# Both weightings of a pair moved into one run at the opening of the next step (second attention of a four-layer graph network)

**Profile.** The page is one execution under the profiler, slowest core; times in us unless marked ns, Lnnn a source line. Parts: engine busy times, 40 slices in busy tenths (PEclk is TensorE's granted clock), DMA queues, the critical chain, the costliest instruction groups (busy, mean ns, idle before and its releaser), DMA issues. The chain is left out here.

```text
span 2474.7 us, 71970 instructions
## 1 busy us (share of the span) xinstructions
PE 2435.3 (98%) x20544; PEld 2301.0 (93%) x20544; DVE 2270.0 (92%) x8796; ACT 1670.1 (67%) x5713; POOL 826.3 (33%) x1515
## 2 busy tenths in 40 slices
PE   8999999989999999999999999999999989999998
PEld 7999999989999999999999999989999989999997
DVE  6999888879998888999999899999999989999998
ACT  6999888974444444555655588877887765555555
POOL 1221221211111111343333355555555543343334
PEclk9999999999999999999999999999999999999999
DMA  6333333334233232534434432223322224434432
GB/s 148 74 78 85 85 83 73 79 81 113 66 68 71 62 74 70 148 90 101 102 89 106 107 98 64 64 64 78 72 64 64 73 59 95 106 92 99 105 89 80
DMA packets 636300, 211.73 MB, mean 86 GB/s; under 512 B 513008, under 2 KB 636144, under 8 KB 636144
## 3 DMA queue, kind: packets, MB, share of 16 engines
q1 hardware_dynamic: 636144, 210.19, 35.0%
HBM read 147.20 MB, written 62.91 MB: 85 GB/s over the span
## 5 line engine op out<-in xcount | busy, mean ns | idle before, releaser
L775 ACT ACTIVATE prob<-score,neg_max 128x128 f32<-128x128 f32 x1536 | 596.2, 394 | 75.3 <-DVE neg_max L1065 74.9
L626 PE MATMUL bank<-w_hi,xT_hi 128*128 128x384 f32 x1728 | 598.6, 346 | 0.0
L626 PE MATMUL bank<-w_hi,xT_lo 128*128 128x384 f32 x1728 | 582.2, 337 | 0.0
L626 PE MATMUL bank<-w_lo,xT_hi 128*128 128x384 f32 x1728 | 582.0, 337 | 0.0
L626 PEld LDWEIGHTS bank<-w_lo,xT_hi 128*128 128x128 f32 x1728 | 325.7, 188 | 0.0
L626 PEld LDWEIGHTS bank<-w_hi,xT_hi 128*128 128x128 f32 x1728 | 325.2, 188 | 0.0
L626 PEld LDWEIGHTS bank<-w_hi,xT_lo 128*128 128x128 f32 x1728 | 324.8, 188 | 0.0
L775 ACT ACTIVATION_READ_ACCUMULATOR prob<-score,neg_max 128x1 f32 x1536 | 295.5, 192 | 0.0
L882 ACT ACTIVATE side_hi<-score 128x384 fp32r<-128x384 f32 x192 | 101.0, 526 | 210.8 <-DVE score L1353 210.8
L430 PE MATMUL bank<-xT_hi,w_hi 128*128 128x256 f32 x1152 | 212.7, 293 | 10.8 <-ACT w_hi L696 8.4
L492 PE MATMUL bank<-ident,prob 128*128 128x128 f32 x1536 | 200.4, 277 | 7.6 <-POOL prob L1491 3.9
(11 more groups left out here) (125 smaller groups left out, 6262.0 us busy)
## 6 DMA issues: line engine op xcount, KB each, us to landing
between<-y_out SPq DMA_DIRECT2D x256, 192.0 KB, 1.9
x_in<-between SPq DMA_DIRECT2D x512, 96.0 KB, 2.9
x_res<-between SPq DMA_DIRECT2D x96, 384.0 KB, 3.3
adj_in<-in_adj SPq DMA_DIRECT2D x160, 128.0 KB, 3.0
x_in<-in_x SPq DMA_DIRECT2D x128, 96.0 KB, 3.1
x_res<-in_x SPq DMA_DIRECT2D x32, 384.0 KB, 3.4
out_dram<-y_out SPq DMA_DIRECT2D x64, 192.0 KB, 1.9
w_raw<-in_L_gnn_Wk SPq DMA_DIRECT2D x2, 576.0 KB, 5.5
```

The source lines that it names most:

```text
L626: last = nc.tensor.matmul(dst, xT[a][:, c, g * N:(g + 1) * N], w[b][:, weight, c, :], start=x == 0, stop=x == len(steps) - 1)
L775: last = nc.scalar.activation(prob[g][:, r, m, :], score[g][:, r, m, :], ACT.Exp, bias=neg_max[g][:, hd:hd + 1], scale=-1.0, accum_out=p_s ...
```

**Old kernel.**

- median of 3 runs: 2476.91 us (2476.07 to 2478.56)
- the profiled execution: 2476.47 us, span 2474.7 us, granted clock 0.996
- TensorE busy in the span: 2435.3 us (98%)
- VectorE, ScalarE, GpSimd busy: 2270.0 us (92%), 1670.1 us (67%), 826.3 us (33%)
- second attention: about 1425 to 2036 us of the span
- one step of it: 19.25 us (L1474, once in each step, starts at 1428.8 us the first time and at 2025.7 us the 32nd: 596.9 / 31)

**Computes.**

```python
def _L2_gnn_ref(x, spatial_encoding, edge_encoding, Wq, Wk, Wv, bv, Wo, bo):
    NUM_HEADS = 12                      # HEAD = 32
    scale = jnp.asarray(HIDDEN, x.dtype) ** (-0.5)
    q = (x @ Wq.T).reshape(b, n, NUM_HEADS, HEAD)
    k = (x @ Wk.T).reshape(b, n, NUM_HEADS, HEAD)
    v = (x @ Wv.T + bv).reshape(b, n, NUM_HEADS, HEAD)
    bias = (spatial_encoding + edge_encoding)[:, None]      # both are adj
    scores = jnp.einsum('bqhd,bkhd->bhqk', q, k) * scale + bias
    row_nonzero = jnp.any(scores != 0, axis=-1, keepdims=True)
    scores = jnp.where(row_nonzero, scores, -jnp.inf)
    p = jax.nn.softmax(scores, axis=-1)
    p = jnp.nan_to_num(p)
    out = jnp.einsum('bhqk,bkhd->bqhd', p, v).reshape(b, n, h)
    return out @ Wo.T + bo
...
x = _layernorm(x + _L2_gnn_ref(x, adj, adj, L2_gnn_Wq, ..., L2_gnn_bo), axis=-1)
```

**Change tried.** In the second attention TensorE now weighs both graphs of a pair one after the other at the opening of the next step, ahead of scores 0 of that step, and mixes both there, between the first part of q and the rest of it; before, graph 0 was weighed ahead of the transposes of graph 1 and mixed behind them, in its own step. ScalarE makes the last exponentials of graph 1 ahead of the copies of the transposes of graph 0, and copies the weighting of graph 0 at the opening of the next step. VectorE makes both low halves at the opening of the step, the residual of graph 0 ahead of the take-over of scores 1, and the statistics, means and scalings of both graphs together, behind the last scaling of the probabilities. GpSimd makes both row factors one after the other, ahead of the low half of the new rows. The splitting of weights on ScalarE moves from the end of the step to its opening. The first attention keeps its order inside the steps; its last row work is in another order.

```diff
--- before.py
+++ after.py
@@ -546,15 +546,13 @@
                         q_of_high()
                     if main:
                         if not is_first(i):
-                            if ph["masked"]:
-                                weigh_values(I - 1, R0 - 2, o, 0)
+                            weigh_values(I - 1, R0 - 2, o, 0, isinstance(i, int) and i == 1)
                             weigh_values(I - 1, R0 - 2, o, 1)
                         scores(I, s, 0, is_first(i))
                     if opening and not (main and ph["masked"]):
                         q_of_high()
                     if main and not is_first(i):
-                        if ph["masked"]:
-                            mix_heads(I - 1, 0)
+                        mix_heads(I - 1, 0)
                         mix_heads(I - 1, 1)
                     if opening:
                         pe.wait_ge(xT_lo_ready, i + 2 + P0)
@@ -589,17 +587,15 @@
                         if opening:
                             opening_v(J, o, 1)
                         if main:
-                            weigh_values(I, R0, s, 0, is_first(i))
                             transpose_prob(I, 1, range(R))
                             if is_first(i):
                                 await_weight(3)
-                            mix_heads(I, 0)
 
                 step(-1, 1, main=False)
                 run_pairs(pe, step)
-                for g in range(0 if ph["masked"] else 1, 2):
+                for g in range(2):
                     weigh_values(PAIRS * (k + 1) - 1, 2 * (PAIRS * (ph["r"] + 1) - 1), 1, g)
-                for g in range(0 if ph["masked"] else 1, 2):
+                for g in range(2):
                     mix_heads(PAIRS * (k + 1) - 1, g)
 
             def convolution(ph):
@@ -795,9 +791,8 @@
                     I, J, o = i + PAIRS * k, i + 1 + PAIRS * k, 1 - s
                     opening = not is_last(i)
                     closing = main and not is_first(i)
-                    if closing and ph["masked"]:
+                    if closing:
                         copy_att(I - 1, 0)
-                    if closing:
                         copy_att(I - 1, 1)
                     if main and opening and ph["masked"]:
                         rows_high(*rows_of(ph, i + 2), s)
@@ -806,7 +801,7 @@
                     if not main and p == 0:
                         split_weights(0, range(C * len(ph["weights"])))
                         act.wait_ge(bq_ready, 1)
-                    if main and ph["masked"]:
+                    if main:
                         split_weights(p + 1, split_here(p + 1, i))
                     if main:
                         exps(I, 0, (0,))
@@ -843,19 +838,18 @@
                         rows_high(ph, 1, 1)
                     if main:
                         exps(I, 1, (2,))
-                        copy_probT(I, 0)
+                        if ph["masked"]:
+                            copy_probT(I, 0)
                         exps(I, 1, (3,))
                         if not ph["masked"]:
-                            split_weights(p + 1, split_here(p + 1, i))
-                            copy_att(I, 0)
+                            copy_probT(I, 0)
                         copy_probT(I, 1)
                         if opening and not ph["masked"]:
                             rows_high(*rows_of(ph, i + 2), s)
 
                 step(-1, 1, main=False)
                 run_pairs(act, step, PAIRS)
-                if ph["masked"]:
-                    copy_att(PAIRS * (k + 1) - 1, 0)
+                copy_att(PAIRS * (k + 1) - 1, 0)
                 copy_att(PAIRS * (k + 1) - 1, 1)
 
             def convolution(ph):
@@ -1120,11 +1114,11 @@
                     n, R0 = 2 * I + g, i + PAIRS * ph["r"]
                     dve.wait_ge(mixed_in_psum, n + 1)
                     dve.wait_ge(res_loaded[s], slot_count(R0, s))
+                    hold(dve, result_ready, 2 * (i - 1 + PAIRS * ph["p"]) + g + 1)
                     sums = PAIR_BANKS[g][:, 0:D]
                     if ph["masked"]:
 
                         dve.wait_ge(rcp_ready, 2 * (n + 1))
-                        hold(dve, result_ready, 2 * (i - 1 + PAIRS * ph["p"]) + g + 1)
                         nc.vector.tensor_tensor(
                             y[g][:, :].rearrange("p (m r d) -> p m r d", m=C, r=R), sums.rearrange("p (m r d) -> p m r d", m=C, r=R),
                             p_rcp[g][:, :].rearrange("p (r m) -> p m r", m=C).unsqueeze(3).to_broadcast([128, C, R, HD]),
@@ -1187,16 +1181,15 @@
                                 normalise(ph, i - 1, g)
                     else:
                         if closing:
+                            att_low(I - 1, 0)
                             att_low(I - 1, 1)
-                        take_scores(I, s, 0, 0)
-                        take_scores(I, s, 0, 1)
-                        if closing:
-                            normalise(ph, i - 1, 0)
-                        take_scores(I, s, 0, 2)
-                        take_scores(I, s, 0, 3)
+                        for r in range(R):
+                            take_scores(I, s, 0, r)
                         gate_rows(i, I, 0)
                         softmax_rcp(i, I, 0, 0)
                         prepare(p + 1, i, 1)
+                        if closing:
+                            residual(i - 1, I - 1, o, 0)
                         take_scores(I, s, 1, 0)
                         take_scores(I, s, 1, 1)
                         softmax_rcp(i, I, 0, 1)
@@ -1209,39 +1202,32 @@
                         if opening:
                             opening_v(J, o, 0)
                         copy_probT_rest(I)
-                        if closing:
-                            row_stats(ph, i - 1, 1)
                         softmax_rcp(i, I, 1, 1)
                         scale_last_half(i)
-                        att_low(I, 0)
                         if opening:
                             opening_v(J, o, 1)
                         if closing:
-                            row_mean(ph, i - 1, 1)
+                            row_stats(ph, i - 1, 0)
+                            row_stats(ph, i - 1, 1)
+                            for g in range(2):
+                                row_mean(ph, i - 1, g)
                         if opening:
                             transpose_rows(*rows_of(ph, i + 2), s)
                         if closing:
-                            normalise(ph, i - 1, 1)
-                        residual(i, I, s, 0)
-                        row_stats(ph, i, 0)
-                        row_mean(ph, i, 0)
+                            for g in range(2):
+                                normalise(ph, i - 1, g)
 
                 step(-1, 1, main=False)
                 run_pairs(dve, step, PAIRS)
-                if not ph["masked"]:
-                    att_low(PAIRS * (k + 1) - 1, 1)
-                if ph["masked"]:
-                    residual(PAIRS - 1, PAIRS * (k + 1) - 1, 1, 0)
-                    row_stats(ph, PAIRS - 1, 0)
-                    row_mean(ph, PAIRS - 1, 0)
-                else:
-                    normalise(ph, PAIRS - 1, 0)
-                residual(PAIRS - 1, PAIRS * (k + 1) - 1, 1, 1)
-                row_stats(ph, PAIRS - 1, 1)
-                row_mean(ph, PAIRS - 1, 1)
-                if ph["masked"]:
-                    normalise(ph, PAIRS - 1, 0)
-                normalise(ph, PAIRS - 1, 1)
+                for g in range(2):
+                    if not ph["masked"]:
+                        att_low(PAIRS * (k + 1) - 1, g)
+                for g in range(2):
+                    residual(PAIRS - 1, PAIRS * (k + 1) - 1, 1, g)
+                    row_stats(ph, PAIRS - 1, g)
+                    row_mean(ph, PAIRS - 1, g)
+                for g in range(2):
+                    normalise(ph, PAIRS - 1, g)
 
             def sum_context(ph, i, g):
                 n = 2 * (i + PAIRS * ph["k"]) + g
@@ -1500,11 +1486,10 @@
                             add_bo(i, s)
                             scale_prob(i, I, 1)
                             if not is_first(i):
-                                make_rstd(ph, i - 1, 1)
+                                for g in range(2):
+                                    make_rstd(ph, i - 1, g)
                     if not is_last(i):
                         rows_low(*rows_of(ph, i + 2), s)
-                    if main and not ph["masked"]:
-                        make_rstd(ph, i, 0)
                     if main and ph["masked"] and not is_first(i):
                         for g in range(2):
                             make_rstd(ph, i - 1, g)
@@ -1554,7 +1539,7 @@
 
                 before = PHASES[ph["p"] - 1]
                 if before["kind"] == "attention":
-                    for g in range(0 if before["masked"] else 1, 2):
+                    for g in range(2):
                         make_rstd(before, PAIRS - 1, g)
                 run_pairs(pool, step)
```

**After the run.** The kernel now needs 0.71% more time.

The changed kernel takes 2493.3 us (median of 4 runs, 2491.24 to 2500.79) against 2476.6 us before: 16.7 us or 0.7% slower, ratio 1.0071 with a 95% interval of 1.0058 to 1.0084. The profiled execution has a span of 2489.5 us at a granted clock of 0.996, as before.

The account below looks back on a forecast made before the run. The prediction took TensorE as the bound, VectorE close behind, and a VectorE-TensorE loop of 12.9 + 6.8 = 19.7 us against 19.25 us, 14 us over 31 steps. It forecast 2489 us, 0.5% slower, range 2467 to 2499 us.

Parts of the forecast that it names:

- Slower, by a loop from low half 0 over both mixings: Second attention: VectorE-TensorE loop over both mixings and scores 1 grows to 19.7 us against 19.25 us; 0.55 for slower.
- VectorE's part is 12.9 us, with 0.4 us of waiting for the factors, and the cast of the new rows ahead of the copies: VectorE's stretch from take-over of scores 1 to the last low half, 13.47 us before, would take 12.9 us.
- TensorE gains about 0.23 us per step from saved turns: TensorE in the second attention: one 0.25 us turn into a weighting disappears, about 0.23 us per step, 7 us in all.
- The term: Longer VectorE-TensorE loop in the second attention: 12.9 + 6.8 = 19.7 us against 19.25 us, 0.45 us more per step.
- its own sum of 14 us: Second attention: 0.45 us more in each of 31 steps from the longer loop, 14 us.
- VectorE's order may close up better, 2470 us: Rival: low half 0 ready when TensorE needs it, only saved turns left, 2470 us; 0.27 for faster by over 0.2%.

Follow-up runs that it names:

- the run with the scalings beside GpSimd: Against the changed kernel, VectorE's new rows transposed ahead of the statistics, both row scalings behind the next step's low halves: 2497.2 us, ratio 1.0080 to the kernel before.

**Why the prediction was right, and where its steps were off.**

**The main cause.** The changed kernel is 16.7 us slower (2493.3 against 2476.6 us) because TensorE, which sets the pace of the second attention, now waits at the opening of each step for two things that VectorE's new list makes late: the transposed new rows, whose high half the first part of q reads, and low half 0 (the low half of the weighted values of graph 0), which mixing 0 (the product with Wo for graph 0) reads. VectorE now makes the statistics and means of both graphs ahead of the transposing (1730.93 to 1732.14 us in the timeline of a typical step, 1.2 us), and both scalings, the second 0.45 us late for GpSimd's factor, ahead of the low halves. With the rows transposed ahead of the statistics and the scalings moved behind the take-over of scores 0 of the next step (where VectorE reads them from TensorE's banks), and nothing else changed, the kernel took 2477.6 us, ratio to the kernel before 1.0007 (0.9997 to 1.0016): 15.7 of the 16.7 us were back. This run shows that the place of VectorE's work is the cause; it does not part the share of the rows from that of the scalings. It also ends an overlap of the scaling with GpSimd's low half of the new rows, which takes 2.08 us in the changed kernel in place of 1.83 us, but that is not what TensorE waits for: GpSimd ends at 1736.16 us and TensorE reads its result at 1738.25 us.

**The step as a sum.** Measured from start to start of TensorE's groups, a typical step is 19.73 - 19.17 = 0.56 us longer. The opening costs 0.46 us: 0.29 us ahead of the first part of q, 0.06 us ahead of mixing 0 and 0.11 us within the mixings (3.23 us, against 3.12 us in the run with VectorE's work moved). The last transposes and the two weightings cost 0.38 us more (3.26 against 2.88 us). The saved turns give 0.28 us back: 0.19 us at the mixings (3.12 us in one run, 1.75 + 1.56 us apart) and 0.09 us behind the last part of v (1.65 us from its start to the transposes, against 1.74 us to weighting 0).

**"Slower, by a loop from low half 0 over both mixings": the direction was right, the loop was closed at the wrong place.** The prediction said that both mixings now stand between low half 0 and scores 1, that VectorE would wait for scores 1, and that the loop would be 19.7 us long. The typical step is 19.73 us, mixing 0 does start 0.06 us behind low half 0, and VectorE's wait for scores 1 is 1.29 us, "over 1 us" as forecast. But with mixing 1 moved behind scores 1, which takes 1.57 us out of that loop, the kernel still took 2493.4 us. The loop closes one wait later, at v of graph 0: from the start of mixing 0 TensorE works without a break until v (1735.02 to 1747.4 us, 12.4 us), and from the take-over of v VectorE needs 7.3 us to the end of low half 0 (1727.70 to 1734.96 us). 12.4 + 7.3 = 19.7 us. Behind the take-over of scores 1 VectorE reaches v 0.23 us ahead of TensorE, so the loop over scores 1 alone would have closed in 19.5 us. That the forecast of 19.7 us met the typical step so closely is in part luck; only the run with mixing 1 moved tells the two loops apart.

**"VectorE's part is 12.9 us, with 0.4 us of waiting for the factors, and the cast of the new rows ahead of the copies": right in size, near enough.** The changed kernel's typical step has 19.73 - (1741.93 - 1734.96) = 12.8 us from the take-over of scores 1 to the end of low half 0, with the 0.23 us of waiting for v in it, so 12.5 us of VectorE's own; the wait for the second factor is 0.45 us. What the prediction held small was the other input of the opening: the high half of the rows delays the first part of q, which starts 1.17 us behind the start of scores 0 where it was 0.88 us before. Both inputs are late together, which speaks for freeing both; no run freed one alone.

**"TensorE gains about 0.23 us per step from saved turns": near in size (0.28 us), but half of the account was left out.** Weighting 0 ahead of the transposes of graph 1 and mixing 0 behind them had been cover. The first covered VectorE's last scaling of the probabilities, the second ScalarE's copies. Without the first, TensorE waits some 0.3 us for that scaling in each step (9.6 us in 31 steps, against 0.5 us before), in spite of the earlier exponentials. With weighting 0 alone put back ahead of the transposes, the wait did not vanish but moved: weighting 1 then stood 0.86 us (17.2 us in 20 steps) for ScalarE's copies, and the kernel took 2502.9 us. With the inputs of the opening in time and this wait left, steps took about 19.3 us against 19.17 us, as 0.38 - 0.28 = 0.10 us says: by themselves the saved turns do not pay for the lost cover.

**The size.** 12.4 us were forecast (2489 against 2476.6 us), 16.7 us came. The term was 0.45 us per step and measured 0.53 us (19.78 against 19.25 us, all steps), which makes 2.5 us of the difference; the forecast was set about 2 us below its own sum of 14 us, which makes most of the rest.

**"VectorE's order may close up better, 2470 us": not here, but near.** With VectorE's order closed up by hand the time was 2477.6 us, not 2470 us, because of the lost cover.

**What stays open.** With TensorE's old order and all else as changed the kernel took 2506.9 us, but in part through a clash in which VectorE's scaling lost over 1.6 us to GpSimd, where in the changed kernel GpSimd lost 0.25 us, so the share of TensorE's order in the 16.7 us was not measured by itself. In the steps of that run in which VectorE did not lose, the opening cost 0.3 us with TensorE's old order. Which of the two moves in VectorE's list brings the time back was not parted either, nor were the earlier exponentials and the earlier last scaling run alone.

**What to carry to other kernels.**

When a block of work is moved on the engine that sets the pace, ask what it was covering where it stood: a product between a producer and its consumer is free time for the other engines, and moving it away can cost more (0.38 us per step here) than the turns it saves (0.28 us). Look at the order of the list of the engine next in load: what the pace-setting engine reads first in its next step should be made first, and work that nobody waits for (statistics, scalings of a result) belongs into that engine's own idle time. A loop through two engines is measured at the last wait on it, so take the wait that closes it away and see whether the time moves before a cause is named.

**What the runs showed of the hardware.**

A row scaling on VectorE (tensor_scalar, 128x384 fp32, SBUF to SBUF) takes 0.48 us alone and up to 2.14 us while GpSimd runs a subtraction of two 128x768 fp32 tiles; it then ends about 0.2 us behind GpSimd's operation. This answer of the run with the scalings beside GpSimd has the smallest, median and largest duration in ns:

```profile
L1013 DVE TENSOR_SCALAR y_out<-y,y_mv,y_rstd x64: 470/478/2004, 1459.1 to 2062.5; 128x384 f32<-128x384 f32 x64
```

The other engine can lose as well. In the changed kernel the scaling starts first (1733.97 us, GpSimd at 1734.08 us), stays at 0.48 us, and GpSimd's subtraction takes 2.08 us where it took 1.83 us before. In one step of the same run GpSimd started only after the scaling's end, and took 1.84 us:

```profile
1693.52 0.99 DVE L1013 TENSOR_SCALAR y_out<-y,y_mv,y_rstd 128x384 f32<-128x384 f32 x2
...
1694.55 1.84 POOL L1443 TENSOR_TENSOR xT_lo<-hT,xT_hi 128x768 fp32r<-128x768 f32 x1 [0.56 <-ACT xT_hi L704]
```

With starts only 0.10 us apart either may lose: in the run without the TensorE part the scaling started 0.10 us ahead of GpSimd in most steps, and took 2.13 to 2.14 us in some of them, while in others GpSimd took 2.08 us. In the second half of the phase these steps lasted 21.1 and 19.5 us. That the runs of this kernel spread over 24 us may come from how often each happens, but only one of them was profiled. The Trainium skill, SBUF — State Buffer, section "Who interferes with whom", says that a tensor_scalar in a two-port mode and a GpSimd instruction hold a shared pair of ports exclusively, and that the one that issues later blocks until the other has ended. The rows agree that one of the two keeps its time and the other pays: where GpSimd had 1.8 us left at the start of the scaling, the scaling grew by 1.5 us, and where the scaling had 0.37 us left, GpSimd grew by 0.25 us. On the order they agree only in part, since the scaling that lost in the run without the TensorE part had started first in the trace.
